# SwitchHead attention in a four-phase kernel: the order of the transposes, the spread of the reciprocals, and who copies the second head's transposed probabilities

### Which function is being tuned?

```python
def _moe_attn(x, Wq, Wk, Wv, Wo, Wsel_v, Wsel_o):
    q = _rope(jnp.einsum('bsd,hdp->bhsp', x, Wq))
    k = _rope(jnp.einsum('bsd,hdp->bhsp', x, Wk))
    gv = _gate(x, Wsel_v)
    v = jnp.einsum('bsd,bhse,hedp->bhsp', x, gv, Wv)
    att = jax.nn.softmax(jnp.einsum('bhsp,bhtp->bhst', q, k) / np.sqrt(P), axis=-1)
    o = jnp.einsum('bhst,bhtp->bhsp', att, v)
    go = _gate(x, Wsel_o)
    return jnp.einsum('bhsp,bhse,hepd->bsd', o, go, Wo)
```

### What does the change do?

In a turn, both transpose groups now stand behind the output projection, and the projection V and the q/k projection behind them, at the end of the turn; the list of turn 2 holds two V tiles. VectorE copies the second head's turned probabilities, ScalarE only the first head's. The reciprocals (128 x 8) are spread by GpSimd to 128 x 512 in a new buffer SX, which TensorE turns with 4 transposes of 128 x 128 a half; before, it took 8 matmuls a half with the reciprocal broadcast as weights and the identity as data.

```diff
--- before.py
+++ after.py
@@ -858,7 +858,7 @@
         self.OG = [sb(f"OG{u}", [128, 2, 512]) for u in range(self.NG)]
         self.P = [sb(f"P{u}", [128, L]) for u in range(self.NP)]
         self.MX, self.M1 = sb("MX", [128, 8]), sb("M1", [128, 64])
-        self.SU, self.SR = sb("SU", [128, 2, 4, 2]), sb("SR", [128, 2, 4, 2])
+        self.SU, self.SR, self.SX = sb("SU", [128, 2, 4, 2]), sb("SR", [128, 2, 4, 2]), sb("SX", [128, 4, 2, 64])
         self.TT, self.TG = sb("TT", [128, 512]), sb("TG", [128, 3, 512])
         self.GVJ = [sb(f"GVJ{u}", [128, NT, 16]) for u in range(2)]
         self.TMP = c.shared
@@ -891,7 +891,7 @@
         c.norm_count = self.NORMS + len(norms)
         for name in ("consts_in", "zeroed", "ln_chain", "ln_out", "top_v", "own_top", "b2_done", "spill_out", "top_done", "gates_out", "gv_out", "raw_done", "swap_in", "turn_done",
                      "rope_done", "wq_in", "wv_in", "gvj_in", "v_done", "mx_done", "values_done",
-                     "o_done", "recip_done", "ot_done", "og_done", "wo_in", "onto_done", "outt_done", "wf_in", "xn_in", "aff_done",
+                     "o_done", "recip_done", "spread", "ot_done", "og_done", "wo_in", "onto_done", "outt_done", "wf_in", "xn_in", "aff_done",
                      "t_in", "t_s", "t_v", "ij_in", "d_f", "d_hi", "d_mid", "d_lo", "d_res"):
             self.__setattr__(name, ctx.enter_context(nc.semaphore("s_" + name)))
         self.og_in = [ctx.enter_context(nc.semaphore(f"s_og_in{u}")) for u in range(self.NG)]
@@ -962,8 +962,6 @@
             out.append(("values", *self.pair(g // 8), g % 8))
             if g % 4 == 3:
                 out.extend([("keep", *self.of_half(g // 4)), ("sums", *self.of_half(g // 4))])
-        next(turns, None)
-        next(vs, None)
         if due(self.GATED):
             h, e = part(self.GATED)
             out.append(("gated", *self.of_half(h), e))
@@ -973,8 +971,7 @@
             if e == 3:
                 out.append(("collect", *self.of_half(h)))
         next(turns, None)
-        if d in (2, 4):
-            self.qk(m // 8 + 1, d // 2 - 1)
+        next(turns, None)
         if due(self.GATED - 2):
             h, e = part(self.GATED - 2)
             out.append(("gate_in", *self.of_half(h), e))
@@ -982,6 +979,10 @@
             next(ahead, None)
         if m % 4 == 0 and due(4):
             out.append(("recip", *self.of_half(m // 4 - 1)))
+        for _ in range(2 if m == 2 else 1):
+            next(vs, None)
+        if d in (2, 4):
+            self.qk(m // 8 + 1, d // 2 - 1)
 
     def norm_pieces(self, kind, b):
 
@@ -1366,12 +1367,11 @@
                 ins.then_inc(self.values_done, 1)
             elif kind == "sums":
                 k = self.half(*step[1:])
-                pe.wait_ge(self.recip_done, k + 1)
+                pe.wait_ge(self.spread, k + 1)
                 r.empty(pe, step)
                 for t in range(4):
-                    for h in range(2):
-                        ins = pe.matmul(ps[64 * h:64 * h + 64, 128 * t:128 * t + 128],
-                                        self.SR[:, k % 2, t, h:h + 1].to_broadcast([128, 64]), c.ident[:, :], start=True, stop=True)
+                    ins = pe.transpose(ps[:, 128 * t:128 * t + 128], self.SX[:, t, :, :].rearrange("p h n -> p (h n)"),
+                                       c.ident[:, :])
                 ins.then_inc(*r.fill(step))
             elif kind == "onto":
                 q, e = step[3:]
@@ -1490,7 +1490,7 @@
                     s.wait_ge(self.recip_done, g // 4 - 1)
                 s.activation(self.P[x % self.NP][:, :], ps, ACT.Exp, bias=self.MX[:, x % 8:x % 8 + 1],
                              accum_out=self.SU[:, g // 4 % 2, g % 4, step[4]:step[4] + 1]).then_inc(*r.take(step))
-            elif kind == "turn":
+            elif kind == "turn" and step[4] == 0:
                 g = self.tile(*step[1:4])
                 r.filled(s, step)
                 if g == 0:
@@ -1653,13 +1653,19 @@
                 if x >= 8:
                     r.taken(v, self.old("row", x - 8))
                 v.tensor_reduce(self.MX[:, x % 8:x % 8 + 1], ps, AX.X, ALU.max, negate=True).then_inc(self.mx_done, 1)
+            elif kind == "turn" and step[4] == 1:
+                g = self.tile(*step[1:4])
+                r.filled(v, step)
+                if g > 1:
+                    v.wait_ge(self.values_done, g - 1)
+                v.tensor_copy(self.PT[g % 2][:, 1, :, :].rearrange("p k n -> p (k n)"), ps).then_inc(*r.take(step))
             elif kind == "recip":
                 k = self.half(*step[1:])
                 for t in range(4):
                     for h in range(2):
                         r.taken(v, ("row", b, j, 4 * (k % 2) + t, h))
                 if k > 1:
-                    r.filled(v, ("sums", *self.of_half(k - 2)))
+                    v.wait_ge(self.spread, k - 1)
                 v.reciprocal(self.SR[:, k % 2, :, :], self.SU[:, k % 2, :, :]).then_inc(self.recip_done, 1)
             elif kind == "collect":
                 q, k = step[3], self.half(*step[1:])
@@ -1871,6 +1877,13 @@
                 g.wait_ge(self.d_mid, step[2] + 1)
                 g.wait_ge(self.d_res, 2 * step[2] + 1)
                 g.tensor_tensor(self.Y0, self.Y0, self.GT[:, 1, :], ALU.subtract).then_inc(self.d_res, 1)
+            elif step[0] == "recip":
+                k = self.half(*step[1:])
+                g.wait_ge(self.recip_done, k + 1)
+                if k > 0:
+                    self.r.filled(g, ("sums", *self.of_half(k - 1)))
+                g.tensor_copy(self.SX[:, :, :, :].rearrange("p t h n -> p (t h) n"),
+                              bcast(self.SR[:, k % 2, :, :].rearrange("p t h -> p (t h)"), 64)).then_inc(self.spread, 1)
             elif step[0] == "sums":
                 k = self.half(*step[1:])
                 self.r.taken(g, step)
```

### What did one profiled run look like?

The page is one execution under the profiler, slowest core; times in us unless marked ns, Lnnn a source line. Parts: engine busy times, 40 slices in busy tenths (PEclk is TensorE's granted clock), DMA queues, the critical chain, the costliest instruction groups (busy, mean ns, idle before and its releaser), DMA issues.

```text
span 5582.0 us, 85214 instructions
## 1 busy us (share of the span) xinstructions
PE 4879.6 (87%) x31108; PEld 2539.3 (45%) x31146; DVE 3586.2 (64%) x4077; ACT 2936.6 (53%) x3839; POOL 2269.4 (41%) x1393
## 2 busy tenths in 40 slices
PE   7898998679999999999999989999788888888856
PEld 2333333345565556555565555565333332222225
DVE  5889999755555554555545565553676678778831
ACT  5655555245445544455454444454355657767743
POOL 4887888334543453434534333443211221120015
PEclk8999999889999999999999999999799999999978
DMA  4555555222332232222322322233211111111005
GB/s 149 179 186 185 183 192 189 76 58 70 85 82 80 71 92 67 71 80 72 90 67 72 84 72 76 62 91 85 49 37 36 38 37 20 29 24 24 2 17 173
DMA packets 202381, 467.67 MB, mean 84 GB/s; under 512 B 35179, under 2 KB 52078, under 8 KB 201316
## 3 DMA queue, kind: packets, MB, share of 16 engines
q1 hardware_dynamic: 198968, 455.89, 28.0%
q0 software_dynamic: 3008, 6.32, 0.3%
HBM read 417.51 MB, written 33.99 MB: 81 GB/s over the span
## 4 chain that ended last, share of the span: by engine, by line
PE 63%; issue 16%; DVE 10%; ACT 7%; POOL 3%; DMA 0%; SPq 0%; DVEq 0%; POOLq 0%; ACTq 0%
PE ps L2245 8%; PE ps L1333 7%; PE ps L1352 7%; PE ps L1384 6%; PE ps L1344 5%; PE ps L1364 5%; PE ps L544 4%; PE ps L2216 3%; PE ps L2198 3%; ACT n_P L2296 3%; PE ps L491 2%; DVE ps L709 2%; PE ps L1326 2%; DVE m_HH L730 1%; POOL s_OG L1861 1%
## 5 line engine op out<-in xcount | busy, mean ns | idle before, releaser
L2375 DVE TENSOR_REDUCE n_MX<-ps 128x2 f32<-128x1024 f32 (+6 forms) x1034 | 983.0, 980 | 238.8 <-PE ps L2198 137.7
L2296 ACT ACTIVATE n_P<-ps 128x1024 f32<-128x1024 f32 (+4 forms) x1022 | 825.1, 838 | 418.0 <-PE ps L2216 226.9
L1491 ACT ACTIVATE s_P<-ps,s_MX 128x1024 f32<-128x1024 f32 x512 | 570.5, 1115 | 707.7 <-DVE s_MX L1655 698.3
L1500 ACT ACTIVATE shared<-ps 128x1024 f32<-128x1024 f32 x512 | 523.1, 1022 | 715.4 <-PE ps L1352 715.4
L1655 DVE TENSOR_REDUCE s_MX<-ps 128x1 f32<-128x1024 f32 x512 | 601.4, 1216 | 349.7 <-PE ps L1344 349.3
L1647 DVE TENSOR_TENSOR XTB<-ps,s_GVJ 128x1024 f32<-128x1024 f32 x256 | 313.6, 1225 | 673.7 <-PE ps L1333 673.0
L767 POOL TENSOR_TENSOR m_PR<-m_HH,m_CS 128x1024 f32<-128x1024 f32 x256 | 606.2, 2383 | 162.4 <-issue 145.7
L1861 POOL TENSOR_TENSOR s_OG<-s_OG,s_OT 128x1024 f32<-128x1024 f32 x256 | 605.6, 2383 | 149.8 <-DMA s_OG<-s_gt 149.8
L1333 PE MATMUL ps<-s_WV,XTB 128*128 128x512 f32 x1024 | 508.9, 621 | 96.1 <-ACT s_P L1491 94.1
L1352 PE MATMUL ps<-ident,s_P 128*128 128x128 f32 x4096 | 548.2, 277 | 37.6 <-ACT s_P L1491 37.6
L1352 PEld LDWEIGHTS ps<-ident,s_P 128*128 128x128 f32 x4096 | 462.5, 141 | 220.8 <-issue 180.8
(11 more groups left out here) (350 smaller groups left out, 6250.3 us busy)
## 6 DMA issues: line engine op xcount, KB each, us to landing
m_CS<-m_rows_c SPq DMA_DIRECT2D x256, 512.0 KB
s_OG<-s_gt SPq DMA_DIRECT2D x512, 256.0 KB, 3.9
m_BS<-m_rows_c SPq DMA_DIRECT2D x80, 512.0 KB
s_WV<-in_s_v SPq DMA_DIRECT2D x32, 512.0 KB, 3.5
s_TA<-XTB SPq DMA_DIRECT2D x256, 64.0 KB, 2.3
s_WO<-in_s_o SPq DMA_DIRECT2D x32, 512.0 KB, 4.8
g_WB<-in_g_wx SPq DMA_DIRECT2D x23, 578.0 KB
n_parts<-n_PT SPq DMA_DIRECT2D x14, 768.0 KB, 3.3
```

What stands on the lines that cost most here:

```text
L2296: ins = s.activation(P[:, at:at + x.shape[1], lo:512], x[:, :, lo:512], ACT.Exp, scale=scale)
L2375: ins = v.tensor_reduce(self.MX[:, q, at:at + x.shape[1], hp, t], x[:, :, 0:width], AX.X, ALU.max)
```

### How long did it take before?

| | before |
|---|---|
| median of 3 runs | 5580.07 us |
| the profiled execution: its own time / span | 5584.15 / 5582.0 us |
| busy: TensorE, VectorE, ScalarE, GpSimd | 4879.6 (87%), 3586.2 (64%), 2936.6 (53%), 2269.4 (41%) us |
| granted TensorE clock, mean | 0.959 |
| 1250 to 4000 us: TensorE busy | 2575.8 of 2750 us |
| 2500 to 3000 us: TensorE, VectorE, ScalarE, GpSimd busy | 465.5, 274.6, 239.6, 214.9 us |
| granted clock 1250 to 2000 / 2000 to 3500 / 3500 to 4000 us | 1.00 / 0.98 to 0.99 / 0.93 |

### Faster or slower?

Change in run time: -1.8%.

The changed kernel takes 5477.55 us (median of 4 runs, 5472.71 to 5480.44); the kernel before, beside it, 5575.61 us. The ratio is 0.9824, 95% interval 0.9807 to 0.9841, so about 98 us less.

A forecast was written before the change was run, and what follows sets the result against it. The prediction took TensorE to set the pace in the SwitchHead stage. From 5580 us it took 33 for removed work, 50 for waits and 15 for slowing after stalls, and added 10 for moved work: 5492 us, range 5440 to 5550.

The forecast's parts named there:

- TensorE sets the pace, and its waits for the exponentials are what can be won: SwitchHead stage, 1250 to 4000 us: TensorE busy 2576 of 2750 us, at most 174 us of waiting to win.
- Some 50 of the 94 us of waiting for exponentials come back, and 15 us for the slower clock behind stalls: Projection V and transposes wait 71.8 and 21.7 us for exponentials; some 50 us return, plus 15 us from slowing after stalls.
- VectorE's copy costs 10 us: VectorE takes a 1.2 us copy per query tile; the next scores wait for it, late VectorE pieces costing 10 us.
- The removed matmuls are worth 33 us: Reciprocals: four transposes, 0.53 us, replace 16 matmul records, 1.05 us, per half; 33 us saved over 64 halves.
- GpSimd's spread hides: GpSimd's spread of the reciprocals, about 1.3 us, hides behind projection, scores and values.
- The feared outcome: Scores wait 0.5 us 256 times for VectorE's copy, exponential waits stay: 5675 us; chance 0.07 of slower by over 0.2%.

### Why was the prediction right, with two terms far too small?

The main cause of the 98 us is the new order of the steps, as forecast, but its size and the price of VectorE's copy were both mis-sized, and the errors nearly cancelled; that the total came so near was luck. With the order alone (ScalarE copying both heads, the reciprocals as before) the kernel took 5423 us beside 5582 us, 159 us less; with order and GpSimd's spread of the reciprocals 5401 us; with all three parts 5478 us. Below, V is one tile of the projection V, and a slot is one of the three PSUM regions that scores, transposes, V and the q/k projection fill in rotation.

- **"TensorE sets the pace, and its waits for the exponentials are what can be won": right.** With the order alone its idle time in SwitchHead's scores (the phase, below) went from 178 to 56 us.
- **"Some 50 of the 94 us of waiting for exponentials come back, and 15 us for the slower clock behind stalls" (65 us): the mechanism right, the size wrong.** The order alone gave 159 us. Waits for the exponentials fell by 99 us (131.7 to 32.6 over the whole phase; the forecast had looked at a shorter stretch with 94 us and gave back only half), all of TensorE's idle time by 122 us, and its busy time by 38 us for the same instructions (the granted clock of the phase was 0.98 before and 0.99 then; how much of the 38 us is the clock is not shown). An undisturbed turn was not shorter, 9.15 us before and 9.2 after (one place in each trace), so the gain is in stalls that no longer happen. What makes it work is the rotation of the three PSUM slots. Before, V took the slot of the first head's scores with values and one transpose group between, about 3 us, while row maximum and exponential alone need about 2.5 us. After, the second transposes and V take the slots of the scores about 5 and 6 us behind them. With the transposes grouped in the same way but both they and V moved ahead of the output projection, 3 and 4 us behind the scores, the kernel took 5569 us, 146 us more than with the order alone, and TensorE waited 98 us for exponentials. The rotation's other end matters as well, which the forecast left out: in a plain turn V's slot now goes to transposes that come after the next scores, values and output projection. With only the output projection moved ahead of V in the old rotation, V waited 50 us instead of 94, but the next scores waited 81 us for V's slot, and the kernel was 22 us slower.
- **"VectorE's copy costs 10 us": the step that failed.** In the new order the copy costs 77 us: 5478 us with it, 5401 us without (84 us by the ratio of each to the kernel before, measured beside it). Moved alone in the old order it cost 38 us. The forecast looked for the cost at the copy, where V does hide it: in the new order the scores do not wait for it. The cost arises behind it. VectorE works its list in order, and in each of 256 turns it first waits for the transposes (606 us of idling in all, with the rest of its list behind) and then copies for 1.22 us. Maxima and V's multiplication come late by this; the shares of the two are not shown. Waits for exponentials rose from 28.2 to 53.8 us, those for V's slot from 5.5 to 29.4 us, and TensorE's busy time by 34 us. Nothing was won in return: with order and spread, where it made both copies, ScalarE waited 972 us for the maxima, so it had room for them.
- **"The removed matmuls are worth 33 us": somewhat too high.** Beside the order alone, spread and transposes gave 22 us (5423 to 5401). TensorE's own time for this work fell by 25 us (67.3 to 42.0 us).
- **"GpSimd's spread hides": true in the new order only, and the reason given was incomplete.** The time on TensorE is long enough, but what decides is what GpSimd has ahead of the spread. The new order also puts the q/k projection behind the reciprocals in the list. In the old one GpSimd first waits for the DMA of the rotary embedding, and the spread alone made the kernel 202 us slower, with 222 us of waiting for it in 35 places.
- **The feared outcome, the scores waiting for the late copy 0.5 us in every tile, 128 us, and the waits for exponentials staying, 5675 us in all:** VectorE is late indeed, but that cost 77 us, and not by the scores waiting for the copy; the waits for exponentials fell instead of staying, and the order won far more than the copy cost.

The forecast was 5580 - 33 - 65 + 10 = 5492 us. The terms -65 and +10 were really -159 and +77. Their sums, -55 and -82, differ by far less than the terms, and the spread's -33 was -22. By the ratios to the kernel before measured beside each, the three parts are -160, -22 and +84, which makes the 98 us.

What stays open: with both transpose groups and V ahead of the output projection, the phase was 144 us longer than with the order alone, and 72 of these show as longer busy time of the same instructions. An undisturbed turn took 9.36 us there instead of 9.20, which over 256 turns would be 41 us (an estimate from one place in each trace). Why is not shown, nor how much a lower clock adds (0.98 in the phase instead of 0.99).

### What carries over to other kernels?

- Where several kinds of steps share PSUM slots in strict rotation, write down for every step who held the slot before it and how much TensorE work lies between. Compare both ends, filling and emptying, with the reader's latency, and leave slack for the reader's side work; moving one step shifts every partner.
- Giving an engine work "that fits under TensorE" costs what the rest of its in-order list loses. Look first at who waits for whom: here ScalarE waited 972 us for VectorE, and moving a copy from ScalarE to VectorE cost 77 us.
- A short helper step on an in-order engine should stand in the list ahead of a step there that waits for a DMA: the same spread gave 22 us in one list and cost 202 us in the other.

### What did the runs show of the hardware?

A stall costs more than its length. In the kernel before, TensorE waited 1.43 us until 2780.7 us and 1.71 us until 2783.6 us, with 1.1 us of work between. The granted clock (the column before the DMA share) fell to 0.50 in the second wait and stood there for about 7 us (an estimate from the clocks of the first four rows):

```profile
2780.00:2783.00 3.00, 1.09 (x16) 0.85 (x16) 2.49 (x5) 0.80 (x1) 1.12 (x1) 0.93 0.35 74
2783.00:2785.50 2.50, 1.95 (x9) 1.98 (x10) 0.29 (x1) 2.50 (x6) 2.42 (x2) 0.50 0.70 186
2785.50:2788.90 3.40, 3.40 (x5) 1.33 (x5) 0.00 (x0) 1.03 (x2) 3.40 (x3) 0.50 0.00 0
2788.90:2791.00 2.10, 2.10 (x8) 0.89 (x7) 2.03 (x2) 0.00 (x0) 2.10 (x2) 0.88 0.00 0
2791.00:2795.00 4.00, 4.00 (x40) 2.60 (x40) 1.67 (x3) 3.11 (x4) 1.49 (x1) 1.00 0.50 131
```

There a tile of the projection V took 3.62 us instead of 1.88. From 1200 to 3700 us the mean granted clock was 0.99 before, 1.00 with the order alone, and 0.95 with the spread alone, where TensorE stood still for some 6 us about once a pair. The Trainium skill ("TensorE: Matmul & The Clock Gate", section "What's actually happening") has just two levels, 1.2 and 2.4 GHz; the trace agrees, 0.50 and 1.00 in stretches that hold no transition. Its section "A second HAM failure mode: psum-queue depth-cycling" tells of a bf16 kernel in which frequent short idling between matmul groups, as they cycle through PSUM, makes the clock go to and fro between the two levels. The fall above came in a wait of that kind, a transpose group (f32) waiting for its slot; how often this happens in the kernel was not counted.

Also new to me: GpSimd's broadcast copy of 128 x 512 f32 took 0.61 us, where its elementwise product of the same size took 1.27 us. I had put the spread at 1.3 us. And a copy of 128 x 1024 f32 out of PSUM took VectorE 1.22 us and ScalarE 1.02 us.
